# Triangular inverses of a delta-rule recurrence: the levels up to 16 on VectorE instead of TensorE, and 16 convolution taps on TensorE

## Chip, cores and metric

One Trainium2 chip, one program on 8 cores: four sequences, two cores for each, and each core computes one half of a sequence. The metric is the device time of the slowest core in microseconds, the median of several runs. An engine is one of TensorE (matrix products and transposes through it, called PE in the profile), VectorE (DVE), ScalarE (ACT), GpSimd (POOL) and SyncE (SP, which issues transfers here).

## The reference, cut to what matters

Two decoder layers follow one another. The change touches the first block alone, `L0_attn`, a gated delta rule with two causal convolutions beside it, whose results a small router mixes:

```python
q = silu(dw_causal_conv(x @ Wq, conv_q_w)); k = ...; v = ...        # 4 heads of 64
T = tril(-(kb @ k^T), -1)                                           # kb = beta * k, per head
for i in range(1, c): T[i, :i] += T[i] @ T[:, :i]                   # T := (I - T)^-1 - I
T = T + eye(c);  u = T @ v;  w = T @ kb
scan: u_i = u - w @ S;  o_i = q @ S + tril(q @ k^T) @ u_i;  S = S + k^T @ u_i
local_out = dw_causal_conv(v, local_w)      # 7 taps per channel
mid_out   = dw_causal_conv(v, mid_w)        # 25 taps per channel
outs = [local_out, mid_out, o, v]           # then features, router, mix, norm, Wo
```

Behind it come cross attention, a ternary feed-forward block, attention over a bank of 2048 keys, a second cross attention and a tiled spline block.

## The kernel before

Everything that is changed stands in `delta_attention` (from line 307), in two programs of it that run one behind the other: the projections (from line 357: x by the weights, the short convolutions, silu) and the recurrence (from line 608).

A core holds its own half of a sequence, 512 tokens, as four tiles of 128, and computes the first half too (the "prefix") as far as it needs the state S. `own` is 0 for the prefix and 1 for the core's own half; `j` counts the two pairs of tiles of a half, `t` all eight tiles ("passes"). The reference's chunk is 32 tokens; the kernel takes a whole tile of 128 as a chunk, which gives the same result.

The inverse of the 128x128 unit triangle of each tile and head (16 of them per half, in `T_pre` and `T_own`) is built by doubling. Diagonal blocks of size s are inverted, then two neighbours are joined into one of 2s: the lower left block is T2 times A times T1. A level is these steps for each pair of tiles; the number after the name is the line where it is defined:

- GpSimd `take_KU` (984) gathers the columns of the second blocks of A (`KU`, made by `take_kk`), ScalarE `take_T` (855; its copy stands in 857) those of T.
- TensorE `products` (684) multiplies A by the first blocks, `turn_T` (671) transposes the second blocks.
- ScalarE `take_P` (864) and `take_U` (879) copy both out of PSUM.
- TensorE `corrections` (693) multiplies them.
- VectorE `grow` (1085) merges the result into T with a mask (`copy_predicated`, mask `pairs`). In the last two levels (s = 32, 64) it is ScalarE's `grow_blocks` (871) instead.

Before the first level T is the identity (a copy made by GpSimd in the projections, line 381), and `start_T` (1075) on VectorE puts in the entries next to the diagonal, which is level s = 1. The six levels s = 2 to 64 then run on TensorE:

```python
LEVELS = [1, 2, 4, 8, 16, 32, 64]     # line 71
NL = len(LEVELS) - 1                  # line 531, levels of a half on TensorE
ND_L = LEVELS.index(32) - 1           # line 533, those merged by VectorE
```

Beside the levels stands work that is tucked in between the products of a level and its corrections, in an order written out by hand for each engine (TensorE's from line 768). In the prefix levels: turning k, q and v (`turn_qk`, `turn_v`), turning the normalised k and q back (`turn_back`), and the products k k^T and q k^T of the own half (`products_of`, 654). In the own levels: transposing the finished T (`turn_all`), the values w and u (`values`, 701) and the first steps of the state S (`less_wS`, `state`; VectorE's sum is `next_S`, 1091). `mask_kq` (1080) masks q k^T on VectorE and signals `am`, for which TensorE waits ahead of the own levels (line 787). Behind the levels come the last four passes: `less_wS(t)`, `state(t)`, `outputs(t)` and, behind `outputs` of passes 4 and 5, `turn_branch`, which transposes the results of the two convolutions and waits for the semaphore `br_r`.

The convolutions are 64 taps (7 and 25 taps, each for two chunks of 128 channels). A tap is one VectorE instruction over 128x512: `branch = v * w + branch` (`conv`, 1044). VectorE's order (from line 1098 on) has so many of them between two waits of the levels, by numbers such as `conv(7 if n == 0 else 10 if n == 1 else 5 if n < ND_L else 7)`; the last one signals `br_r`. Every engine's `Steps` (line 79) lets an instruction wait until the one before it, or the one before that (`lag=1`), is done. The engines meet by semaphores alone; there is no scheduler.

Loads: `conv_loads` are issued by GpSimd at the start of the projections, `delta_loads` (among them `localw`, `midw`) by SyncE. SyncE also loads the ternary weights, once `br_r` is set (line 611).

Several names are views of one buffer, and the trace prints the buffer: `vT`, the input of the convolutions, is `ywq`; the second blocks of A lie in `kT` and those of T in `qT`; u of the prefix lies in `W_pre`, that of the own half in `O`; `PS` is PSUM.

## Time and profile before

| what | value |
|---|---|
| three runs | 496.76, 500.2 and 513.34 us; median 500.2 us |
| the profiled execution | 493.56 us |
| its span on the slowest core | 491.8 us (the eight cores: 488.2 to 491.8) |
| mean clock granted to TensorE, slowest core | 0.908 of full |
| recurrence within the span | 44.9 to 170.6 us |

The profiled execution is one run, recorded on its slowest core; the span is what lies between its first and last instruction there, and 1.8 us of the 493.56 lie around it. Times within the trace are us from the start of the span. In a row of the timeline the first number is where an instruction (or a row of like ones, with their count) starts, the second how long it takes until the last one ends, and a number in brackets the idle time of the engine ahead of it, with what ended that. TensorE's clock has two levels in the records, 0.5 and 1.0.

### The profile page before, as it was taken

The numbers are of one execution on the slowest core, as the hardware profiler recorded it, in microseconds if no ns is written. First come the engines' busy times: TensorE is split into PE (matmuls) and PEld (weight loads), VectorE is DVE, ScalarE is ACT, GpSimd is POOL, SyncE is SP. The second block draws the span as 40 slices with busy tenths as digits, with TensorE's granted clock in tenths as the row PEclk, the third lists the DMA queues.
The fourth block names the chain that finished last, engine by engine and source line by source line (L and its number), as shares of the span: only waits on it lengthen the run. The fifth ranks groups of instructions, "written<-read, shape, count | busy, mean of one in ns | idle before, by whom it ended". The sixth has DMA issues, their size and how long they took to land.

```text
span 491.8 us, 7187 instructions; the slowest of 8 cores (488.2 to 491.8 us)
## 1 busy us (share of the span) xinstructions
PE 406.6 (83%) x2391; PEld 325.0 (66%) x2393; DVE 315.7 (64%) x823; ACT 237.7 (48%) x651; POOL 64.1 (13%) x74
## 2 busy tenths in 40 slices
PE   2994789999989799978799788899999986995850
PEld 1463678889987458864678257588888875874520
DVE  0586696788975957454857997638511435477567
ACT  1566778784864242235577645122222574880200
POOL 8000256231207500001001100000000000001000
PEclk9987999999999955978899999999999998899585
DMA  7530000000022055632000041400000000000001
GB/s 177 157 136 3 0 1 2 2 1 1 2 75 98 0 143 125 162 114 82 1 1 2 0 173 32 140 0 2 1 1 0 1 0 1 2 0 1 0 1 43
DMA packets 22950, 20.71 MB, mean 42 GB/s; under 512 B 10635, under 2 KB 21400, under 8 KB 22400
## 3 DMA queue, kind: packets, MB, share of 16 engines
q1 hardware_dynamic: 22784, 20.23, 13.6%
q0 software_dynamic: 128, 0.02, 0.3%
q8 instruction: 19, 0.31, 0.3%
q14 instruction: 19, 0.16, 0.1%
HBM read 19.68 MB, written 0.56 MB: 41 GB/s over the span
## 4 chain that ended last, share of the span: by engine, by line
PE 33%; DVE 13%; ACT 7%; issue 3%; ACTq 0%; DVEq 0%
PE PS L2034 6%; PE PS L2041 6%; PE PS L1562 5%; PE PS L1544 3%; ACT sc L1572 2%; PE PS L2122 2%; PE PS L1998 2%; PE PS L2499 2%; PE PS L2114 1%; PE PS L295 1%; DVE sc L1608 1%; PE PS L1675 1%; PE PS L1553 1%; PE PS L1837 1%; PE PS L2012 1%
## 5 line engine op out<-in xcount | busy, mean ns | idle before, releaser
L1054 DVE SCALAR_TENSOR_TENSOR branch<-ywq,midw,branch 128x512 f32<-128x512 f32 x48 | 36.0, 815 | 0.1
L2034 PE MATMUL PS<-bias,bk 128*128 128x256 f32 x128 | 32.8, 381 | 1.5 <-ACT bias L301 1.5
L2041 PE MATMUL PS<-bv,xvw 128*128 128x256 f32 x128 | 32.5, 379 | 0.0
L2075 ACT ACTIVATE xvw<-PS 128x256 f32<-128x256 f32 x32 | 12.3, 384 | 40.8 <-PE PS L2034 40.7
L989 POOL COPY kT<-KU 128x512 f32<-128x512 f32 x24 | 19.6, 819 | 82.6 <-ACT KU L862 44.6
L1572 ACT ACTIVATE sc<-PS,minus_max,rq 128x78 f32<-128x78 f32 x64 | 25.7, 433 | 5.4 <-DVE minus_max L1601 5.3
L2034 PEld LDWEIGHTS PS<-bias,bk 128*128 128x128 f32 x128 | 24.0, 190 | 5.1 <-ACT bias L301 2.0
L2041 PEld LDWEIGHTS PS<-bv,xvw 128*128 128x128 f32 x128 | 24.3, 190 | 3.4
L2391 POOL TENSOR_TENSOR resid<-xa,bet 128x512 f32<-128x512 f32 x2 | 2.5, 1270 | 176.2 <-DVE xa L253 176.2
L1562 PE MATMUL PS<-xvw,pT 128*128 128x256 f32 x80 | 20.5, 411 | 0.2 <-ACT pT L1580 0.2
L1562 PE MATMUL PS<-O,pT 128*128 128x256 f32 x80 | 19.8, 401 | 0.2 <-ACT pT L1580 0.2
L1562 PEld LDWEIGHTS PS<-xvw,pT 128*128 128x128 f32 x80 | 15.9, 206 | 3.5 <-issue 1.2
L1562 PEld LDWEIGHTS PS<-O,pT 128*128 128x128 f32 x80 | 16.0, 205 | 2.6 <-issue 0.4
L478 DVE SCALAR_TENSOR_TENSOR acckv<-rawkv,convw,acckv 128x512 f32<-128x512 f32 x24 | 16.1, 746 | 2.2 <-ACT acckv L445 2.1
L689 PE MATMUL PS<-T_pre,kT 128*128 128x128 f32 x96 | 13.2, 280 | 4.7 <-POOL kT L989 2.1
L2122 PE MATMUL PS<-xT,ywq 128*128 128x256 f32 x64 | 15.3, 387 | 1.5 <-ACT xT L301 1.5
L301 ACT ACTIVATE xT<-PS 128x512 f32<-128x512 f32 x8 | 4.8, 597 | 23.4 <-PE PS L295 23.4
L1553 PE MATMUL PS<-ident,sc 128*128 128x128 f32 x80 | 11.6, 287 | 4.8 <-DVE sc L1608 4.7
L1572 ACT ACTIVATE sc<-sc,minus_max 128x77 f32<-128x77 f32 x32 | 11.0, 348 | 9.4 <-DVE minus_max L1594 9.3
L674 PE MATMUL PS<-ident,qT 128*128 128x128 f32 x96 | 14.6, 275 | 1.0 <-ACT qT L857 1.0
L689 PEld LDWEIGHTS PS<-T_pre,kT 128*128 128x128 f32 x96 | 11.7, 191 | 5.7 <-POOL kT L989 3.8
L1580 ACT ACTIVATE pT<-PS 128x512 f32<-128x512 f32 (+1 forms) x24 | 11.2, 526 | 8.6 <-PE PS L1553 8.5
(450 smaller groups left out, 1050.4 us busy)
## 6 DMA issues: line engine op xcount, KB each, us to landing
bk<-in_L_xattn_Wkv SPq DMA_DIRECT2D x1, 2048.0 KB
bv<-in_L_attn_k SPq DMA_DIRECT2D x1, 2048.0 KB, 11.3
bk<-in_L_attn_kT SPq DMA_DIRECT2D x1, 2048.0 KB, 8.2
bv<-in_L_attn_v SPq DMA_DIRECT2D x1, 2048.0 KB, 9.8
bias<-biasrow SPq DMA_DIRECT2D x16, 77.0 KB, 2.8
ywq<-in_L_ffn_w1T SPq DMA_DIRECT2D x1, 1024.0 KB, 6.0
ywo<-in_L_ffn_w2T SPq DMA_DIRECT2D x1, 1024.0 KB, 8.7
ywq<-in_L_xattn_Wq SPq DMA_DIRECT2D x1, 1024.0 KB, 6.2
```

What stands on the lines that cost most here:

```text
L478: do(dve.scalar_tensor_tensor(acc_of(o, own), raw_of(o, own, k), convw[:, o, k:k + 1], acc_of(o, own), ALU.mult, ALU.add), convd if k == K ...
L674: m = pe.transpose(PS[:, NB * own + 2 * j, q * P:(q + 1) * P], Tsec[:, j, q * P:(q + 1) * P], ident[:, :])
L689: m = pe.matmul(PS[:, NB * own + 2 * j + 1, q * P:(q + 1) * P].rearrange("p (h n s) -> p h n s", h=2, s=s), KUsec[:, j, q * P:(q + 1) * P] ...
L989: do(pool.tensor_copy(KUsec[:, j, :].rearrange("p (h n s) -> p h n s", h=2 * H, s=LEVELS[n + 1]), seconds_of(all_heads(KU, own, j), LEVELS ...
L1054: do(dve.scalar_tensor_tensor(dst, v, by, dst, ALU.mult, ALU.add), br_r if job == len(taps) - 1 else None, lag=1)
L1544: m = pe.matmul(PS[:, bank, first * KP:(first + 2) * KP], lhs, rhs, start=True, stop=True)
L1553: m = pe.transpose(PS[:, 4 + n, k % 4 * P:(k % 4 + 1) * P], sc[:, b % 2, :, :].rearrange("p h m -> p (h m)")[:, k * P:(k + 1) * P], ident[ ...
L1562: m = pe.matmul(PS[:, 7, 0:D], pT[:, k, :], self.valued[:, k, :], start=k == 0, stop=k == KC - 1)
L1572: do(act.activation(sc[:, b % 2, s, 0:self.keys], src, ACT.Exp, bias=nm[:, b % 2, s:s + 1], scale=1.0 if self.rq is None else self.rq[:, b ...
L2034: m = pe.matmul(PS[:, 4 + k % 2, 0:W], bk[:, c, n * P:(n + 1) * P], xsT[:, c, half * W:(half + 1) * W], start=c == 0, stop=c == ND - 1)
L2041: m = pe.matmul(PS[:, 6 * half + i, 0:D], gl[:, k % 3, i * P:(i + 1) * P], bv[:, n, :], start=n == 0, stop=n == BC - 1)
L2122: m = pe.matmul(PS[:, base + 1 + j % 3, o % 2 * W:(o % 2 + 1) * W], ywq[:, c, o * P:(o + 1) * P], xT[:, c, half * W:(half + 1) * W], start ...
```

## The change

Diagonal blocks of 16 are inverted on VectorE, and only s = 16, 32, 64 stay on TensorE: three levels for each half in place of six. 16 of the 64 taps (mid_w, taps 0 to 15 of channel chunk 0) become matrix products on TensorE with diagonal weights. The constants, and the weights that GpSimd makes in the projections where it made the identity for `T_own`:

```diff
-LEVELS = [1, 2, 4, 8, 16, 32, 64]
+LEVELS = [16, 32, 64]
+BLK = 16
+QD = 32
+PE_TAPS = 16
...
+        conv_loads += [(midw[:, :, :], chunks(A["L0_attn_mid_w"]))]
...
+                tapw = T_own[:, :, :].rearrange("p t n -> p (t n)").rearrange("p (k n) -> p k n", k=PE_TAPS)
...
-                            for m in (T_pre, T_own):
-                                do(pool.tensor_copy(m[:, :, :].rearrange("p t (h n) -> p (t h) n", h=H), rows(ident[:, :], NB * H)), lag=1)
+                            do(pool.memset(T_pre[:, :, :], 0.0), lag=1)
+                            pool.wait_ge(conv_in, 16 * len(conv_loads))
+                            for k in range(PE_TAPS):
+                                do(pool.tensor_scalar(tapw[:, k, :], ident[:, :], midw[:, 0, k:k + 1], None, ALU.mult), lag=1)
```

The inverse: ScalarE copies the diagonal 32x32 blocks of k k^T out of PSUM into a scratch (`blocks_out`). VectorE transposes them in 32x32 squares, so that each partition holds a whole 16x16 block, picks the half of the rows by a mask (`halves`), inverts the blocks by doubling (s = 1 by a copy, s = 2, 4, 8 by products and sums), transposes back, and VectorE and ScalarE (`place`) write the blocks into T, two quadrants of 32 partitions each:

```diff
+                        def blocks_out(own):
+                            act.wait_ge(gp, of_pair(own, NJ - 1))
+                            if own:
+                                act.wait_ge(sqr, 3 * NJ)
+                            for q in range(P // QD):
+                                r = slice(QD * q, QD * q + QD)
+                                dst = scratch_of(own)[r, 0:QD * BLK].rearrange("p (c u i) -> p i u c", u=2, i=NB * H)
...
+                                do(act.activation(dst, src, ACT.Copy), ex_r, lag=1)
...
+                        def solve(own):
...
+                            dve.wait_ge(ex_r, 4 * (own + 1))
+                            do(dve.transpose(O, Y))
...
+                            do(dve.tensor_scalar(Nv, by_row[:, :, 0, :], halves[:, 0:1], None, ALU.mult))
+                            do(dve.scalar_tensor_tensor(Nv, by_row[:, :, 1, :], halves[:, 1:2], Nv, ALU.mult, ALU.add))
+                            do(dve.tensor_copy(tile_of(T, 1, (2 * (BLK + 1), BLK // 2)), tile_of(N, 1, (2 * (BLK + 1), BLK // 2))))
+                            for s in (2, 4, 8):
+                                n, step = BLK // (2 * s), 2 * s * (BLK + 1)
+                                for p in range(n) if s < 8 else (0,):
...
+                                    do(dve.tensor_tensor(prod, tile_of(N, at + s, (0, s), (1, s), (BLK, s)), tile_of(T, at, (BLK, s), (0, s), (1, s)), ALU.mult), lag=0 if p == n - 1 else n - 1)
+                                do(dve.tensor_reduce(X_[:, 0:n * s * s], tmp[:, 0:n * s ** 3].rearrange("p (x k) -> p x k", k=s), X, ALU.add))
...
+                            do(dve.transpose(flat[:, 0:512], tile_of(T, 0, (BLK, BLK), (0, 2), (1, BLK))), zt_r)
+                            if own:
+                                dve.wait_ge(tz, 1)
+                            for q in range(2, 4):
+                                for u_ in range(2):
+                                    do(dve.tensor_scalar(placed(own, q, u_), solved(own, q, u_), halves[QD * q:QD * q + QD, u_:u_ + 1], None, ALU.mult), t0d, lag=1)
```

The taps on TensorE gather in PSUM bank 7; ScalarE copies the sum into `branch`, and VectorE adds the other nine taps of that chunk to it:

```diff
+                        def mid_taps(ks):
+                            for k in ks:
+                                m = pe.matmul(PS[:, TAP_BANK, :], tapw[:, k, :], window(0, k, KM), start=k == 0, stop=k == PE_TAPS - 1)
...
+                        def take_taps():
+                            act.wait_ge(tp_p, 1)
+                            do(act.activation(branch[:, 1, 0, :], PS[:, TAP_BANK, :], ACT.Copy), tp_c, lag=1)
```

k, q and v are turned separately now, own k is scaled on VectorE (`scale_k`) and own -k made on GpSimd (`minus_own`); GpSimd clears `T_own` once the taps are made. The order of TensorE, and of VectorE behind the prefix's start:

```diff
+                        turn_k(0)
+                        turn_k(1)
+                        mid_taps(range(0, 2))
+                        turn_back_k(0)
+                        mid_taps(range(2, 4))
+                        products_of(0, False, gp)
+                        turn_q()
+                        mid_taps(range(4, 10))
+                        turn_v(0)
+                        mid_taps(range(10, PE_TAPS))
+                        turn_v(1)
                         for n in range(NL):
...
+                            if n == 0:
+                                turn_back_k(1)
...
+                                turn_back_q()
...
+                            if n == 1:
+                                products_of(1, False, gp)
+                        products_of(1, True, kqm)
+                        turn_all(0)
...
                             if n == 1:
                                 values(0)
-                            if n > 2:
-                                less_wS(n - 2)
+                            if n == 2:
+                                state(0)
...
+                            else:
+                                solve(1)
+                                mask_kq(0)
+                                mask_kq(1)
                         for n in range(NL):
-                            conv(7 if n == 0 else 10 if n == 1 else 5 if n < ND_L else 7)
+                            conv((4, 6, 6)[n])
...
+                        next_S(0)
+                        conv(4)
+                        next_S(1)
+                        conv(4)
+                        next_S(2)
+                        conv(3)
+                        next_S(3)
                         conv(len(taps))
```

Behind the own levels TensorE has `less_wS(1)`, `turn_all(1)`, `state(1)`, `values(1)`, `less_wS(2)`, `state(2)`, `start_u(4)`, `less_wS(3)`, `state(3)`, `start_u(5)`, and then the last four passes as before. The first product of a level s = 16 of the own half waits for `am`. SyncE's load of the ternary weights waits for `t0` besides `br_r`.

How the instructions stand on TensorE at the start of the recurrence, before (from the turning back of the prefix's k to the first products of the second level, s = 4):

```order
L649 MATMUL PS<-ident,kt 128x128 x8
L667 MATMUL PS<-U,kn 128x128 x16
L689 MATMUL PS<-T_pre,kT 128x128 x4
L674 MATMUL PS<-ident,qT 128x128 x4
L689 MATMUL PS<-T_pre,kT 128x128 x4
L674 MATMUL PS<-ident,qT 128x128 x4
L698 MATMUL PS<-W_pre,U 128x128 x8
L689 MATMUL PS<-T_pre,kT 128x128 x4
L674 MATMUL PS<-ident,qT 128x128 x4
L689 MATMUL PS<-T_pre,kT 128x128 x4
L674 MATMUL PS<-ident,qT 128x128 x4
L637 MATMUL PS<-ident,ywq 128x128 x8
```

and now (from the turning of k, lines 662, to the first turn of level 16; `ywq,T_own` with 512 columns are the taps):

```order
L662 MATMUL PS<-ident,kT 128x128 x16
L692 MATMUL PS<-ywq,T_own 128x512 x2
L703 MATMUL PS<-ident,kt 128x128 x8
L692 MATMUL PS<-ywq,T_own 128x512 x2
L730 MATMUL PS<-U,kn 128x128 x16
L672 MATMUL PS<-ident,qT 128x128 x8
L692 MATMUL PS<-ywq,T_own 128x512 x6
L687 MATMUL PS<-ident,ywq 128x128 x8
L692 MATMUL PS<-ywq,T_own 128x512 x6
L687 MATMUL PS<-ident,ywq 128x128 x8
L754 MATMUL PS<-T_pre,kT 128x128 x4
L737 MATMUL PS<-ident,qT 128x128 x4
```

Two levels with what was tucked into them have gone from in front, and sixteen products stand between the turns; the last six and the own v stand between the prefix's v and the first level.

VectorE at the start of the own half, before (from the first masks to the second level's merges):

```order
L1052 TENSOR_SCALAR branch<-ywq,midw 128x512 x2
L1083 TENSOR_TENSOR aT<-PS,maskI 128x4x128 x2
L1054 SCALAR_TENSOR_TENSOR branch<-ywq,midw,branch 128x512 x3
L1083 TENSOR_TENSOR aT<-PS,maskI 128x4x128 x2
L1054 SCALAR_TENSOR_TENSOR branch<-ywq,midw,branch 128x512 x7
L1089 COPY_PREDICATED T_own<-pairs,PS 128x256x2 x2
L1054 SCALAR_TENSOR_TENSOR branch<-ywq,midw,branch 128x512 x10
L1089 COPY_PREDICATED T_own<-pairs,PS 128x128x4 x2
```

and now (the end of the own `solve`, its scratch in `ywo`, the four placements, the masks and the first taps):

```order
L1218 TENSOR_TENSOR ywo<-ywo 128x512
L1219 TENSOR_REDUCE ywo<-ywo 128x64
L1223 TENSOR_TENSOR ywo<-ywo 128x512
L1224 TENSOR_REDUCE ywo<-ywo 128x8x8
L1225 STREAM_TRANSPOSE ywo<-ywo 128x512
L1230 TENSOR_SCALAR T_own<-ywo,halves 32x2x8x16 x4
L1235 TENSOR_TENSOR aT<-PS,maskI 128x4x128 x4
L1167 SCALAR_TENSOR_TENSOR branch<-ywq,midw,branch 128x512
L1167 SCALAR_TENSOR_TENSOR branch<-ywq,localw,branch 128x512
```

The masks stood between taps within the prefix's last level; now they stand behind the whole second inverse, and no tap is left between the prefix's second level and them.

VectorE at the end of the taps, before (from the own level 8 on):

```order
L1089 COPY_PREDICATED T_own<-pairs,PS 128x64x8 x2
L1096 TENSOR_TENSOR S<-S,PS 64x2x64 x2
L1054 SCALAR_TENSOR_TENSOR branch<-ywq,midw,branch 128x512 x5
L1089 COPY_PREDICATED T_own<-pairs,PS 128x32x16 x2
L1096 TENSOR_TENSOR S<-S,PS 64x2x64 x2
L1054 SCALAR_TENSOR_TENSOR branch<-ywq,midw,branch 128x512 x7
L1096 TENSOR_TENSOR S<-S,PS 64x2x64 x2
L1054 SCALAR_TENSOR_TENSOR branch<-ywq,midw,branch 128x512 x7
L1096 TENSOR_TENSOR S<-S,PS 64x2x64 x2
L1054 SCALAR_TENSOR_TENSOR branch<-ywq,midw,branch 128x512 x4
L1145 TENSOR_REDUCE sm<-O 128x4x4
```

and now (from the sum of S behind pass 1):

```order
L1248 TENSOR_TENSOR S<-S,PS 64x2x64 x2
L1167 SCALAR_TENSOR_TENSOR branch<-ywq,midw,branch 128x512
L1167 SCALAR_TENSOR_TENSOR branch<-ywq,localw,branch 128x512
L1167 SCALAR_TENSOR_TENSOR branch<-ywq,midw,branch 128x512 x2
L1248 TENSOR_TENSOR S<-S,PS 64x2x64 x2
L1167 SCALAR_TENSOR_TENSOR branch<-ywq,midw,branch 128x512 x3
L1248 TENSOR_TENSOR S<-S,PS 64x2x64 x2
L1167 SCALAR_TENSOR_TENSOR branch<-ywq,midw,branch 128x512 x15
L1294 TENSOR_REDUCE sm<-O 128x4x4
L1294 TENSOR_REDUCE s_<-T_pre 128x4x4
L1248 TENSOR_TENSOR S<-S,PS 64x2x64 x2
```

The taps behind the S of pass 3 were 4 and are 15; the sums of v and the S of pass 4 stand behind them in both orders.

## Rows read from the trace of the kernel before

**Rows 1.** The page, part 1: busy us of each engine (share of the span) xinstructions.

```profile
PE 406.6 (83%) x2391; PEld 325.0 (66%) x2393; DVE 315.7 (64%) x823; ACT 237.7 (48%) x651; POOL 64.1 (13%) x74
```

**Rows 2.** Windows: stretch, its length, busy us of each engine, PEclk, DMA share, GB/s.

```profile
121.10:138.60 17.50, 16.80 (x146) 16.34 (x146) 17.25 (x28) 14.49 (x33) 3.45 (x4) 1.00 0.01 2
```

**Rows 3.** Timeline, TensorE: start us, us, line, operation; where levels begin (own from 105).

```profile
77.34 1.13 PE L689 MATMUL PS<-T_pre,kT 128*128 128x128 f32 x8
...
105.17 1.13 PE L689 MATMUL PS<-T_own,kT 128*128 128x128 f32 x8 [0.66 <-DVE T_own L1089]
...
115.58 1.13 PE L689 MATMUL PS<-T_own,kT 128*128 128x128 f32 x8
...
121.14 1.08 PE L689 MATMUL PS<-T_own,kT 128*128 128x128 f32 x8
...
138.60 1.91 PE L681 MATMUL PS<-ident,T_own 128*128 128x128 f32 x16
```

**Rows 4.** Timeline, VectorE's last taps and what stands behind them.

```profile
134.26 4.72 DVE L1054 SCALAR_TENSOR_TENSOR branch<-ywq,midw,branch 128x512 f32<-128x512 f32 x7
...
142.31 1.21 DVE L1145 TENSOR_REDUCE sm<-O 128x16 f32<-128x1024 f32 x1
...
148.08 0.60 DVE L1096 TENSOR_TENSOR S<-S,PS 64x128 f32<-64x128 f32 x2 [3.44 <-PE PS L736]
...
149.10 1.04 PE L760 MATMUL PS<-ident,branch 128*128 128x128 f32 x8
...
149.98 0.61 PE L728 MATMUL PS<-S,kT 128*128 128x128 f32 x4
...
170.43 0.20 DVE L1187 TENSOR_SCALAR F<-s_ 128x64 f32<-128x64 f32 x1
```

**Rows 5.** Timeline, prices: ScalarE's four copies, two small steps, four 128x512 products.

```profile
54.68 2.06 ACT L862 ACTIVATE KU<-PS 128x512 f32<-128x512 f32 x4 [1.40 <-PE PS L667]
...
65.76 0.19 DVE L112 SCALAR_TENSOR_TENSOR ss<-ss 128x32 f32<-128x32 f32 x1
...
65.87 0.18 DVE L113 SCALAR_TENSOR_TENSOR ss<-ss 128x32 f32<-128x32 f32 x1
...
159.42 3.65 PE L766 MATMUL PS<-xT,rw 128*125 128x512 f32 x8
```

**Rows 6.** Groups of VectorE by form: busy us, mean ns | idle before.

```profile
L1083 DVE TENSOR_TENSOR aT<-PS,maskI 128x512 f32<-128x512 f32 x4 | 2.6, 681 | 2.9 <-PE PS L667 2.9
...
L1769 DVE TENSOR_SCALAR small<-small 128x256 f32<-128x256 f32 x4 | 1.0, 283 | 0.0
...
L1472 DVE COPY msb<-ms 128x512 f32<-128x512 f32 x2 | 0.9, 426 | 0.1
```

**Rows 7.** Timeline, merges into T in short and in longer pieces.

```profile
61.25 2.60 DVE L1089 COPY_PREDICATED T_pre<-pairs,PS 128x512 f32<-128x512 int32 x2 [1.61 <-PE PS L698]
...
67.60 0.72 DVE L1089 COPY_PREDICATED T_pre<-pairs,PS 128x512 f32<-128x512 int32 x1
...
82.15 1.31 DVE L1078 COPY_PREDICATED T_own<-pairs,PS 128x256 f32<-128x256 int32 x2 [2.39 <-ACT KU L862]
```

**Rows 8.** Line 857 (`take_T`), durations ns min/median/max.

```profile
L857 ACT ACTIVATE qT<-T_pre x12: 616/631/678, 56.8 to 92.3; 128x512 f32<-128x512 f32 x12
```

**Rows 9.** Windows, columns as in rows 2: TensorE's clock.

```profile
43.00:49.60 6.60, 4.67 (x22) 4.70 (x23) 3.32 (x11) 4.41 (x8) 0.00 (x0) 0.50 0.02 4
...
49.60:171.00 121.40, 107.31 (x920) 96.25 (x918) 96.64 (x155) 81.64 (x175) 45.15 (x52) 1.00 0.06 18
...
172.20:197.00 24.80, 24.49 (x79) 17.07 (x80) 15.45 (x31) 8.87 (x17) 1.17 (x1) 0.52 0.52 137
```

**Rows 10.** Timeline, TensorE behind idle time.

```profile
44.93 1.94 PE L624 MATMUL PS<-ident,kT 128*128 128x128 f32 x8 [7.09 <-PEq L357]
...
70.48 1.16 PE L689 MATMUL PS<-T_pre,kT 128*128 128x128 f32 x8 [2.09 <-POOL kT L989]
...
171.18 0.60 PE L1270 MATMUL PS<-ident,F 128*56 128x128 f32 x4 [2.03 <-PEq L608]
```

393 lines of the change are left out of this document (229 added, 164 removed).

## The prediction, written before the changed kernel was run

> **What bounds the kernel now.** I read the page's busy times first: TensorE 83% of the span, VectorE 64% [rows 1]. Then the busy time by stage: in the last own levels, 121.1 to 138.6, TensorE is busy 16.80 of 17.5 us and VectorE 17.25, so both are full there [rows 2]. The change touches the recurrence alone, which runs from 44.9 to 170.6 us; what stands behind it is the same in both kernels. A doubling level is a ring. TensorE multiplies and turns, ScalarE copies out, TensorE corrects, VectorE (or ScalarE) merges into T, and nothing of the next level can start before. So I read the timeline next, where each level begins [rows 3]: an own level is 5.6 us when nothing is tucked in (115.58 to 121.14), and 10.4 when `values(0)` is (105.17 to 115.58). Last I read the end of the recurrence on VectorE [rows 4]: its last tap of the convolutions ends at 142.3, before TensorE wants the branches at 149.1, so the taps are just hidden. VectorE then waits 3.44 us.
>
> The sum is made against the profiled execution's own time, 493.56 us, which is 1.3% below the median of the three runs, 500.2; I carry the difference over to the median.
>
> **What goes.** Three of six levels in each half: s = 2, 4, 8. The first product of level 16 stands at 77.34 for the prefix; for the own half at 121.14 [rows 3]. 16 of 64 taps leave VectorE, 16 x 0.68 = 10.9 us (4.72/7 in [rows 4]).
>
> **What comes, up to the prefix levels.** `kk` is made at 55.9, some 0.4 later than now, since VectorE squares own k and clears the unit blocks ahead of `minus_back`. `blocks_out` is four ScalarE copies, as `take_kk` is: 2.1 us [rows 5], so 58.0. Then `solve` on VectorE, each step waiting for the one before:
> two 32x32 transposes of 512 columns, an operation that this trace does not have: between 0.43 (a plain copy of that size) and 0.68 (a product of two operands, one element at a time) [rows 6]; I take the upper row, 1.4 for both, since a transpose has to walk the data one by one. Three small steps of 256, 256 and 8 columns, 0.28 [rows 6] for the first and somewhat more for one with two operands: 0.95. Level 2: eight products of 8 columns and two sums. Small operations start 0.11 apart where they don't wait, and last 0.2 with their wait [rows 5], so 1.25. Level 4, with 64 columns each: 1.45. Level 8: two products and two sums of 512 columns at 0.68 [rows 6], 2.75. Gaps 0.45. Four placements of 256 columns at 0.28 and up [rows 6], 1.25. Sum 9.5 us, so T_pre is whole at 67.5.
> By the Trainium skill (Vector Engine (DVE) Microarchitecture Reference, "The reshape front-end and per-opcode configuration") the transpose sustains one element per cycle and lane; by it the two would be at the upper end of my bounds, as taken.
> Beside this TensorE does its 16 taps. A 128x512 fp32 product is 0.91 (3.65 us for four; each shows as two records) [rows 5], 14.6 in all; four are done before `kk`, which costs nothing, and twelve with both `turn_v` fill TensorE from 55.9 to 69.5, the last wait being for ScalarE's copy of the tap bank. So the prefix levels start at 69.5, by TensorE, and `solve(0)` has 2 us to spare. Against 77.34: 7.8 us gained.
>
> **Prefix levels and the second solve.** A level is 5.0 without additions (5.56 less the 0.6 of `state` in it, [rows 3]). Level 16 with the eight turns of `turn_back_k(1)` 6.0; level 32 with `turn_back_q` and the sixteen products of the own `kk` 8.1; so level 64 starts at 83.6. There `blocks_out(1)` stands on ScalarE ahead of `take_P`: 85.7. `solve(1)` 9.5: 95.2. Behind it in VectorE's queue are the four masks of `kq`, 0.68 each [rows 6]: 97.8. The own level 16 waits for these (`am`), so it starts at 97.8. Today that level starts at 121.14, but the three levels before it carry `turn_all(0)`, `values(0)` and the first steps of S, of which only `turn_all(0)` is done by then in the new order.
>
> **Own levels and tail.** 5.0, 10.4 with `values(0)`, and 5.8 (a third of 121.14 to 138.60) [rows 3]: 119.0, against 138.6. Then `less_wS(1)`, `turn_all(1)` and its copies: `values(1)` at 123.2; two more steps of S at 2.5 us each; S of pass 4 stands at 130.4. All this is 15 us ahead of now. But VectorE has by then issued only 33 of its 48 taps. The last 15 stand behind `next_S(3)`: 15 x 0.68 = 10.2, so the branches are ready at 140.6, and TensorE stands still from about 134 on in `turn_branch(0)`. Behind the taps VectorE has the two sums of v (2.4) and `next_S(4)` (0.6) [rows 4]; `less_wS(5)` waits for that: 143.7. Now it starts at 149.98 [rows 4]. From there to the end of the recurrence, 170.63, the program is unchanged and held by TensorE's order: 20.65. So 164.4 without two more costs: 6.2 us gained. The wait that takes the levels' place is VectorE's queue of taps.
>
> **First cost: narrow pieces.** A merge that writes T in pieces of two floats (level 2) takes 2.60 us for two, one in pieces of four and more 0.72; 256 elements written to every second float take 1.31 for two, nearly as long as 512 dense ones [rows 7]. So an element in a short piece costs up to twice: 0.58 more per 512. `blocks_out` writes single floats 128 bytes apart (4 x 0.58), the products of levels 4 and 8 read 64 bytes apart (1.5), the placements read 128 bytes apart (1.1): 4.9 per half at most, nothing at least. ScalarE's `take_T` reads in pieces of two floats at level 2 and of 64 at the last, and takes 616 to 678 ns over all of them [rows 8], so reads may be nearly free; I take a third, 1.6. In the prefix half it is hidden in the 2 us to spare, in the own half it counts whole: 1.6 (bounds 0 and, over both, 7.8).
> The Trainium skill (SBUF — State Buffer, "cachelines") has a rule that speaks against this change: every access that leaves a 16-byte line pays, and up to four fp32 of stride are free. By it all three places pay in full and the gain of 6.2 is gone. The merges in [rows 7] agree with it for writes; ScalarE's reads don't.
>
> **Second cost: TensorE's clock.** It is 1.00, that is 2.4 GHz, in all of 49.6 to 171, and 0.50 (1.2 GHz) from 43 to 49.6 [rows 9], where work began behind 7.09 us in which TensorE did nothing [rows 10]; eight transposes took 1.94 there, against 1.04 at full clock [rows 4]. It was 0.52 from 172.2 to 197, behind 2.03 us of idling; 2.09 us at 70.48, within the recurrence, did not lower it [rows 9, 10]. The change makes two such holes: about 5 us ahead of the own level 16 (from 94.7, while `solve(1)` and the masks run) and 6.5 us in `turn_branch(0)`. The clock came back 4.7 us after work began at 44.93. In the first hole's wake 5 us of TensorE work are on the path: about 2.0 lost. In the second one's wake `turn_branch` is covered by the sums of v, and 1.0 is lost. Bounds: nothing, and 5.
>
> Sum: -6.2 + 1.6 + 3.0 = -1.6 us. The profiled execution would be 492.0, the median 498.6.
>
> **At no cost, with its cover.** POOL's 16 scaled diagonals in the projection stage stand where a copy of the identity did, and behind them POOL has nothing up to the recurrence; uncovered they would cost some us at its start. The `mid_w` load moves from SP's to POOL's queue behind four small ones; if it landed after the first projection, ScalarE's first scaled copy would wait by so much. Clearing T_own on POOL stands between two `take_KU`, while TensorE is at its last taps. SP's load of the ternary weights waits for `br_r`, 1.8 us earlier than now, and in addition for `t0`, which is long set; its reader is in the next block, 29 us on.
>
> **Rivals.** (1) All pieces cheap and the clock stays up: -6.2, to -8 where the transposes take 0.43 and POOL, which has fewer copies, disturbs VectorE less. For it: ScalarE's cheap reads, and the hole at 70.48 that did no harm. Against: 5 and 6.5 us are longer than the 2.03 that came ahead of a fall. Median 492 to 494. (2) The other side: the second solve is the bound. Blocks out, solve and masks are one chain on which nothing else runs, at full price 2.1+9.5+4.9+2.7 = 19.2 us; the clock falls in the hole and both costs are whole: -6.2+7.8+5 = +6.6, median 507. It decides from 6 us of total excess on. Against it: only writes are shown dear. (3) The stretch at 0.52 behind the recurrence, 172.2 to 197, with TensorE full [rows 9], falls otherwise. Ahead of it the program is the same as now, so I don't expect it; were it at full clock, about 12 us would go: faster by 2.7%, median 487.
>
> **How the numbers follow.** Forecast (-5 to +3) 0.55, rival 1 0.19, rival 2 0.20, rival 3 0.06. A measurement of this kernel tells about 2% from no change, 10 us. Rival 3 and a quarter of rival 1 with the scatter of the runs (496.8 to 513.3) give 0.11 for faster; half of rival 2 gives 0.10 for slower; 0.79 within. The range, 489 to 508, takes in rivals 1 and 2 with 2 us of scatter.
>
> **What would show it.** Right: prefix products of level 16 at 69 to 70 us; a `solve` of 9 to 13 us on VectorE; own level 16 at 98 to 101; 15 taps back to back after `next_S(3)`; TensorE waiting for them some 6 us. The forecast is wrong in its mechanism with taps ending before TensorE has done `outputs(4)`; solves over 15 us; full clock behind both holes; or a clock behind 171 that differs.

## The result, and the profile after

The changed kernel takes 507.74 us (median of four runs, 506.04 to 510.96) against 498.48 of the kernel before on the same chips: a ratio of 1.0219, with a 95% interval from 1.0167 to 1.0271. It is slower by about 11 us. In some executions of any of the kernels a part of the cores runs some per cent longer at a lower granted clock, and the ratios here and below leave these executions out; the traces of c2 and d2 are of such ones, but their recurrence is no longer on those cores than on the others. I had forecast 498.6 and no change that a measurement can tell; the time lies within my range, and the sign is that of rival 2.

The profiled execution took 507.69 us. The page's busy times, against [rows 1]:

```profile
PE 410.0 (81%) x2185; PEld 318.4 (63%) x2185; DVE 314.8 (62%) x866; ACT 226.4 (45%) x610; POOL 63.7 (13%) x79
```

Only TensorE is busy for longer, by 3.4 us, and with fewer instructions; VectorE's, ScalarE's and GpSimd's busy times fell. The time is longer by waiting, and by slower matmuls within TensorE's busy time, as the clock shows below. Where it lies, the timeline of TensorE tells, in the columns of [rows 3]:

```profile
73.94 0.78 PE L687 MATMUL PS<-ident,ywq 128*128 128x128 f32 x4 [4.35 <-ACT branch L927]
74.51 1.92 PE L754 MATMUL PS<-T_pre,kT 128*128 128x128 f32 x8
...
81.64 1.13 PE L754 MATMUL PS<-T_pre,kT 128*128 128x128 f32 x8
...
89.11 1.16 PE L754 MATMUL PS<-T_pre,kT 128*128 128x128 f32 x8
...
94.98 3.58 PE L763 MATMUL PS<-W_pre,U 128*128 128x128 f32 x16 [2.95 <-ACT U L972]
...
109.65 2.05 PE L754 MATMUL PS<-T_own,kT 128*128 128x128 f32 x8 [3.50 <-ACT T_own L945]
...
117.13 1.13 PE L754 MATMUL PS<-T_own,kT 128*128 128x128 f32 x8
...
127.56 1.13 PE L754 MATMUL PS<-T_own,kT 128*128 128x128 f32 x8
...
154.77 1.97 PE L821 MATMUL PS<-ident,branch 128*128 128x128 f32 x8 [6.79 <-DVE branch L1167]
...
157.75 1.19 PE L789 MATMUL PS<-S,kT 128*128 128x128 f32 x4 [1.01 <-DVE S L1248]
...
182.42 0.60 PE L1419 MATMUL PS<-ident,F 128*56 128x128 f32 x4 [2.03 <-PEq L646]
```

The prefix level 16 starts at 74.51, 2.8 us earlier than before, and the own level 16 at 109.65, 11.5 earlier. The brackets give four long waits: 4.35 for ScalarE's copy of the taps, 2.95 for ScalarE again, 3.50 for ScalarE's placement of T_own, and 6.79 for VectorE's last taps. `less_wS(5)` starts at 157.75, 7.8 later than before [rows 4]. The last row stood at 171.18 [rows 10]: 11.2 later, of which 0.5 is the later start of the recurrence. From there to the next block both kernels need the same 44.1 us. The slowest core's span is 14.1 us longer, so 2.9 of them lie still further on, where the program is the same; on cores 0 to 3 of this execution what follows the recurrence takes 319.1 to 320.7 us, as before (319.7 to 320.7), on cores 4 to 7 323.1 to 323.5. Why is not shown.

ScalarE's timeline; L937 is `blocks_out`, L945 `place`, L927 `take_taps`, L977 `take_all(0)`:

```profile
56.48 4.22 ACT L937 ACTIVATE U<-PS 32x512 f32<-32x512 f32 x4 [3.12 <-PE PS L730]
...
70.53 2.73 ACT L945 ACTIVATE T_pre<-U,halves 32x256 f32<-32x256 f32 x4 [4.80 <-DVE U L1225]
73.29 0.60 ACT L927 ACTIVATE branch<-PS 128x512 f32<-128x512 f32 x1
...
89.27 4.22 ACT L937 ACTIVATE ywo<-PS 32x512 f32<-32x512 f32 x4 [0.51 <-PE PS L730]
...
104.60 0.60 ACT L977 ACTIVATE U<-PS 128x512 f32<-128x512 f32 x1 [3.26 <-PE PS L744]
105.37 1.58 ACT L977 ACTIVATE U<-PS 128x512 f32<-128x512 f32 x3 [0.17 <-PE PS L744]
106.82 2.73 ACT L945 ACTIVATE T_own<-ywo,halves 32x256 f32<-32x256 f32 x4
```

`blocks_out` takes 4.22 us for four copies, where dense ones took 2.06 [rows 5]. The copy of the taps was possible from about 69 on and stands behind `place(0)`, which waits for the solve; the own v's second turn on TensorE waits for that copy. `place(1)` stands behind `take_all(0)`, and that waits for TensorE. VectorE:

```profile
60.83 0.71 DVE L1207 STREAM_TRANSPOSE U<-U 128x512 f32<-128x512 f32 x1 [4.71 <-ACT U L937]
...
66.19 1.01 DVE L1218 TENSOR_TENSOR U<-U 128x512 f32<-128x512 f32 x1
67.24 0.69 DVE L1219 TENSOR_REDUCE U<-U 128x64 f32<-128x512 f32 x1
...
70.47 1.91 DVE L1230 TENSOR_SCALAR T_pre<-U,halves 32x256 f32<-32x256 f32 x4
...
105.31 2.48 DVE L1235 TENSOR_TENSOR aT<-PS,maskI 128x512 f32<-128x512 f32 x4
...
144.56 10.15 DVE L1167 SCALAR_TENSOR_TENSOR branch<-ywq,midw,branch 128x512 f32<-128x512 f32 x15
```

A solve is 11.55 us (60.83 to 72.38) and 11.68 in the own half (93.60 to 105.28). In the own half the placements alone take 2.65 us, with GpSimd at work beside them. The masks end at 107.79, yet the own level 16 starts 1.9 later: ScalarE's `place(1)` ends last, at 109.55. The 15 taps take 10.15 us. The clock (windows, columns of [rows 2]), which was 1.00 in all of 49.6 to 171 [rows 9]:

```profile
74.00:77.00 3.00, 3.00 (x16) 3.00 (x17) 2.60 (x12) 2.48 (x6) 0.44 (x1) 0.56 0.00 0
...
94.00:98.60 4.60, 3.58 (x16) 3.39 (x16) 4.18 (x21) 2.73 (x6) 0.00 (x0) 0.63 0.00 0
98.60:110.00 11.40, 6.00 (x50) 5.59 (x51) 11.16 (x17) 7.78 (x14) 4.17 (x6) 0.78 0.01 1
110.00:115.00 5.00, 5.00 (x25) 5.00 (x25) 0.44 (x1) 2.76 (x7) 1.22 (x2) 0.50 0.00 0
115.00:149.00 34.00, 30.45 (x281) 28.28 (x280) 25.71 (x42) 17.85 (x40) 1.58 (x2) 1.00 0.01 1
149.00:165.00 16.00, 9.22 (x42) 8.85 (x43) 13.35 (x21) 3.63 (x8) 5.86 (x6) 0.62 0.44 131
```

Behind each of the holes TensorE works for some microseconds at 1.2 GHz, half of the full 2.4. The own level 16 lies wholly in such a stretch: eight products take 2.05 and 1.92 there, 1.13 in the level behind it.

### The profile page after: what moved, and what is told of

Same layout as the page of the kernel before. It is cut to its first block, busy times and chain, and to the rows that moved or that the text cites. A ratio compares the mean times of both kernels' runs of the same rounds, so it can differ in the third digit from the quotient of the medians.

```text
span 505.9 us, 6724 instructions; the slowest of 8 cores (498.8 to 505.9 us)
## 1 busy us (share of the span) xinstructions
PE 410.0 (81%) x2185; PEld 318.4 (63%) x2185; DVE 314.8 (62%) x866; ACT 226.4 (45%) x610; POOL 63.7 (13%) x79
## 4 chain that ended last, share of the span: by engine, by line
PE 32%; DVE 13%; ACT 6%; issue 3%; ACTq 0%; DVEq 0%
PE PS L2183 6%; PE PS L2190 6%; PE PS L1711 4%; ACT sc L1721 3%; PE PS L1693 2%; PE PS L2271 2%; PE PS L2147 2%; PE PS L2648 2%; DVE sc L1757 1%; PE PS L2263 1%; PE PS L301 1%; PE PS L1824 1%; PE PS L1702 1%; PE PS L1986 1%; PE PS L2161 1%
## 5 line engine op out<-in xcount | busy, mean ns | idle before, releaser
L2183 PE MATMUL PS<-bias,bk 128*128 128x256 f32 x128 | 34.2, 394 | 1.5 <-ACT bias L307 1.5
L2190 PE MATMUL PS<-bv,xvw 128*128 128x256 f32 x128 | 33.7, 390 | 0.0
L1167 DVE SCALAR_TENSOR_TENSOR branch<-ywq,midw,branch 128x512 f32<-128x512 f32 x33 | 23.2, 745 | 0.2
L1711 PE MATMUL PS<-O,pT 128*128 128x256 f32 x80 | 18.3, 380 | 0.2 <-ACT pT L1729 0.2
L1090 POOL COPY kT<-KU 128x512 f32<-128x512 f32 x12 | 8.5, 715 | 71.6 <-ACT KU L953 51.5
L1693 PE MATMUL PS<-O,hidden 128*128 128x160 f32 x64 | 14.0, 386 | 3.3 <-ACT spare L1724 2.5
L1711 PEld LDWEIGHTS PS<-O,pT 128*128 128x128 f32 x80 | 14.8, 190 | 2.2 <-issue 0.4
L2233 DVE TENSOR_TENSOR xb<-xa,PS 128x512 f32<-128x512 f32 x2 | 1.4, 688 | 23.7 <-PE PS L2190 23.7
L1693 PEld LDWEIGHTS PS<-O,hidden 128*128 128x128 f32 x64 | 12.6, 255 | 4.5 <-ACT spare L1724 3.5
L692 PE MATMUL PS<-ywq,T_own 128*128 128x512 f32 x32 | 15.2, 618 | 0.0
```

The source lines that it names most:

```text
L692: m = pe.matmul(PS[:, TAP_BANK, :], tapw[:, k, :], window(0, k, KM), start=k == 0, stop=k == PE_TAPS - 1)
L1167: do(dve.scalar_tensor_tensor(dst, v, by, dst, ALU.mult, ALU.add), br_r if job == len(taps) - 1 else None, lag=0 if same else 1)
L1693: m = pe.matmul(PS[:, bank, first * KP:(first + 2) * KP], lhs, rhs, start=True, stop=True)
L1711: m = pe.matmul(PS[:, 7, 0:D], pT[:, k, :], self.valued[:, k, :], start=k == 0, stop=k == KC - 1)
L2183: m = pe.matmul(PS[:, 4 + k % 2, 0:W], bk[:, c, n * P:(n + 1) * P], xsT[:, c, half * W:(half + 1) * W], start=c == 0, stop=c == ND - 1)
L2190: m = pe.matmul(PS[:, 6 * half + i, 0:D], gl[:, k % 3, i * P:(i + 1) * P], bv[:, n, :], start=n == 0, stop=n == BC - 1)
```

## The experiments

As a finer measure than the whole time I use the length of the recurrence on each core, from the start of its first turn of k to the start of the first turn of F (the rows at 44.93 and 171.18 in [rows 10]), and take the median of the eight cores; the expectations quote it for the slowest core. The ratio is that of the kernel to the kernel before, in runs beside each other.

| kernel | recurrence, us | ratio (95%) |
|---|---|---|
| before | 126.0 | 1 |
| changed | 137.0 | 1.0219 (1.0167 to 1.0271) |
| a1 taps early | 125.0 | 0.9992 (0.9961 to 1.0024) |
| a2 ScalarE's order | 132.1 | 1.0105 (1.0042 to 1.0167) |
| a3 dense writes | 130.1 | 1.0084 (1.0046 to 1.0121) |
| a4 TensorE kept busy | 130.6 | 1.0081 (1.0049 to 1.0113) |
| a5 no levels in solve | 129.6 | 1.0080 (1.0051 to 1.0109) |
| b1 = a1 + a2 + a3 | 126.3 | 1.0036 (0.9992 to 1.0081) |
| b2 = b1, kept busy | 127.3 | 1.0003 (0.9973 to 1.0034) |
| b3 = b1, all taps on VectorE | 129.6 | none |
| c1 = b1, taps behind the merges, T_own cleared later | 115.7 | 0.9826 (0.9789 to 0.9864) |
| c2 = c1, kept busy, masks by pair | 118.8 | none |
| d1 = c1, masks by pair | 115.7 | 0.9839 (0.9787 to 0.9890) |
| d2 = d1, kept busy | 116.0 | none |

Where the table says none there is no ratio, and the kernel is judged by its trace alone.

**a1, the taps.**

```diff
-                                conv(0 if n == 0 else 4)
+                                conv(3 if n == 0 else 5)
...
+                                conv(8)
                                 solve(1)
...
-                            conv((4, 6, 6)[n])
+                            conv((12, 12, 6)[n])
```

> The changed kernel with VectorE's 48 taps put into its idle stretches (before the second solve and in the own levels 16 and 32), so that none is left behind the last S of the prefix. Theory 1 (the 15 taps behind next_S(3) bound the end, 6.79 us of TensorE's wait in turn_branch(0), and the clock falls behind that wait): less_wS(5) comes at about 149.5 of the trace in place of 157.75, TensorE's clock stays at 1.00 to the end of the recurrence, and the kernel is 10 to 12 us faster than the changed one, near the kernel before (ratio to before about 1.00). Rival (the second solve is the bound and the taps only filled time behind it; taps in the own levels delay the merges): at most 3 us faster than the changed kernel.

Measured: 12.0 us less, more than the whole loss of 11.0, with nothing moved but VectorE's taps. On TensorE:

```profile
148.33 1.04 PE L821 MATMUL PS<-ident,branch 128*128 128x128 f32 x8
149.21 0.61 PE L789 MATMUL PS<-S,kT 128*128 128x128 f32 x4
```

`less_wS(5)` comes at 149.21, without a wait, and the clock is 1.00 from 116 to 168. Counted from the first turn of k on the two traced cores, `less_wS(5)` comes 6.9 us earlier and what follows it is 3.5 shorter (21.2 us in place of 24.7), by the clock. In the changed kernel the taps bound the tail; the rival falls.

**a2, ScalarE's order.**

```diff
+                        take_taps()
                         place(0)
-                        take_taps()
...
+                        place(1)
                         take_all(0)
-                        place(1)
```

> The changed kernel with ScalarE's order turned at two places: take_taps ahead of place(0), place(1) ahead of take_all(0). Theory: in each half ScalarE's queue, not VectorE's masks, ends last ahead of level 16. The prefix level 16 starts at about 73.3 (was 74.51), the own one at about 106.5 (was 109.65), by the masks; 3 us faster than the changed kernel. Rival (masks and placements on VectorE hold it anyway): under 1 us.

Measured: 5.0 us less, more than I gave it. The own level 16 waits for VectorE's masks now:

```profile
70.89 2.05 PE L754 MATMUL PS<-T_pre,kT 128*128 128x128 f32 x8 [2.81 <-ACT T_pre L945]
...
104.21 1.85 PE L754 MATMUL PS<-T_own,kT 128*128 128x128 f32 x8 [1.97 <-DVE aT L1235]
```

This core began its recurrence 2.5 us earlier than the changed kernel's, so the two starts are 1.2 and 3.0 earlier as counted from there. The rest of this core's 4.4 us came by the clock: the own level 16 takes 6.65 us in place of 7.48, and the tail is 0.5 shorter. On three other cores that level takes 5.0 us, and the recurrence 130.5 to 130.8.

**a3, dense writes.**

```diff
-                                dst = ....rearrange("p (c u i) -> p i u c", u=2, i=NB * H)
+                                dst = ....rearrange("p (c u i) -> p u c i", u=2, i=NB * H)
-                                src = ....rearrange("p i (u c) -> p i u c", u=2)
+                                src = ....rearrange("p i (u c) -> p u c i", u=2)
```

> blocks_out writes the scratch in runs of 16 floats and reads PSUM at a stride of 128 floats, where it read runs and wrote single floats 128 bytes apart; the same data at the same places. If the write stride is the price (4.22 us for four copies against 2.06 dense), the four take 2.1 us and each half is 2.1 us shorter, 4 us in all. If any stride is as dear, reading too, they stay at 4.2 and nothing changes. If a copy over 32 partitions were dear by itself, also nothing.

The same line's instructions (durations in ns: least, median, most), first in the changed kernel, then in a3:

```profile
L937 ACT ACTIVATE U<-PS x4: 1025/1030/1059, 56.5 to 59.7; 32x512 f32<-32x512 f32 x4
```

```profile
L937 ACT ACTIVATE U<-PS x4: 586/587/589, 57.0 to 58.8; 32x512 f32<-32x512 f32 x4
```

The write in single floats was the whole price: 1,030 ns against 587. Reading PSUM at a stride of 512 bytes costs nothing, and neither does a copy over 32 partitions in place of 128 (a dense one over 128 takes 0.60 us in these traces). The four take 2.42 us, 1.8 less in each half. The recurrence lost 6.9, not 3.6. On the two traced cores 1.8 went ahead of the prefix level 32. TensorE's hole ahead of the prefix level 16 is shorter and the clock stays up there (its products take 1.06 in place of 1.92), but this gained nothing more: TensorE then waits 1.78 us for VectorE's merges, and the level takes 7.3 us where it took 7.1. Another 3.8 went between the prefix's level 64 and the own level 16, where corrections, products of q and `turn_all(0)` take 6.5 us in place of 9.3; the own level 16 is 0.8 shorter and the tail 0.5.

**a4, TensorE kept busy.**

```diff
+                                    for _ in range(34):
+                                        pe.transpose(PS[:, 5, 0:P], ident[:, :], ident[:, :])
                                     pe.wait_ge(tp_c, 1)
...
+                        keep_busy(18, 2)
                         products_of(1, True, kqm)
                         turn_all(0)
+                        pe.wait_ge(ucl, 1)
+                        keep_busy(40, 0)
...
                             outputs(t)
+                            if b == 0:
+                                keep_busy(55, NB)
```

(and 24 more in the last `turn_T` of the prefix)

> The changed kernel with 171 extra 128x128 transposes of the identity on TensorE, in the five stretches where it idles (ahead of the own v's second turn, twice behind the prefix's level 64, behind turn_all(0), ahead of turn_branch(0)); their results are not used. Theory 2 (the clock's fall behind the holes costs about 1.6 us in the prefix level 16, 1.9 between the prefix's end and the own level 16, 2.7 in the own level 16 and 3.5 behind turn_branch(0)): the clock stays at 1.00 from 50 to the end of the recurrence and the kernel is 7 to 10 us faster than the changed one, though it does more. Rival (the clock is a by-product; the waits are on VectorE and ScalarE and end when they end): 0 to 3 us faster, or slower.

Measured: 6.4 us less with 171 instructions more. So the clock is a cause of its own. The windows of a4 on its slowest core, core 5, the first up to the end of the extra work, the second behind `turn_branch(0)`, and the second again on core 2:

```profile
49.60:148.00 98.40, 92.56 (x784) 80.76 (x783) 76.17 (x158) 61.02 (x115) 21.45 (x25) 1.00 0.01 1
...
152.00:158.00 6.00, 6.00 (x32) 6.00 (x32) 3.90 (x7) 1.51 (x4) 3.63 (x4) 0.52 0.88 291
```

```profile
152.00:158.00 6.00, 5.84 (x42) 4.68 (x40) 4.22 (x8) 2.85 (x7) 5.58 (x6) 1.00 0.88 281
```

The tail's share was won on two cores of eight. On all of them, behind the extra 55, TensorE waited 0.77 or 0.78 us, did `turn_branch(0)` in 1.09 and waited 1.88 or 1.89 for VectorE's S. `less_wS(5)` behind that, on core 5 and on core 2:

```profile
151.17 1.19 PE L792 MATMUL PS<-S,kT 128*128 128x128 f32 x4 [1.88 <-DVE S L1260]
```

```profile
151.49 0.68 PE L792 MATMUL PS<-S,kT 128*128 128x128 f32 x4 [1.88 <-DVE S L1260]
```

On six cores the clock was at half again from about there, and the recurrence takes 130.5 to 130.8 us; on cores 2 and 4 it stayed at 1.00, at the same waits, and the recurrence takes 127.6 and 127.7. From `less_wS(5)` to the first turn of F the kernel before takes 21.2 us, the changed one 23.1 to 24.7, a4 23.3 to 23.6 on the six cores and 20.5 on the two. So the clock costs the changed kernel 9.4 us in all (137.0 against 127.6), 3.0 of them at the tail. With the clock held up throughout, it would still be 1.6 us behind the kernel before.

**a5, solve without its levels.** The levels s = 2, 4 and 8 are left out of `solve`, so T is not the inverse and the output differs.

> The changed kernel with the levels s = 2, 4 and 8 left out of solve (products and sums on VectorE; so T is not the inverse and the output differs), 6.9 us less per half. If solve is the chain in both halves: 13.8 us less between the first turn of k and the first turn of F (123), and more by the clock. By my reading of the trace it is the chain in the prefix only down to TensorE's taps (4.9 us, and 1.6 by the clock), while in the own half place(1) waits on ScalarE behind take_all(0) for TensorE's turn_all(0), so that little is gained there: 8 us less in all (129).

Measured: 7.4 us less (129.6), by my reading of the trace and not 13.8 or more. From the prefix's level 64 to the own level 16 it needs 19.99 us on the traced core, the changed kernel 20.54:

```profile
83.77 1.16 PE L754 MATMUL PS<-T_pre,kT 128*128 128x128 f32 x8
...
103.76 1.13 PE L754 MATMUL PS<-T_own,kT 128*128 128x128 f32 x8 [3.52 <-issue]
```

With 6.9 us of VectorE's work gone, this stretch gained half a microsecond here, and 1.1 in the median of the cores (20.0 against 21.1). There the chain through ScalarE and TensorE (`take_kk(1)`, the products of q, `turn_all(0)`, `take_all(0)`, `place(1)`) is longer than solve and masks. It holds TensorE's work at the lower clock: a4, with the solve whole and the clock up, needs 18.7 to 18.8 us on all cores, and there `place(1)` ends 0.9 and the masks 0.2 us ahead of the level.

**b1, all three.**

> All three edits of a1, a2 and a3 together (taps early, ScalarE's order, dense writes of blocks_out). From the first turn of k to the first turn of F the kernel before takes 126.25 us, the changed one 136.97, a1 126.61, a2 132.54, a3 130.01. If the three costs were independent the sum would be 115; the dense writes and the order share the own half's wait for the masks, so I expect 117 to 119, and the kernel 1.5 to 2% faster than before. Rival (the taps, now early, delay the merges and masks once the second solve is earlier): 122 or more, no faster than before.

Measured: 126.3, and the rival is right. The three edits gained 12.0, 5.0 and 6.9 us alone and 10.8 together. The merges of the prefix level 16 (L1241) on VectorE, behind a tap:

```profile
81.69 1.08 DVE L1167 SCALAR_TENSOR_TENSOR branch<-ywq,midw,branch 128x512 f32<-128x512 f32 x1
82.69 1.30 DVE L1241 COPY_PREDICATED T_pre<-pairs,PS 128x512 f32<-128x512 int32 x2
```

and TensorE's wait for them, and for the own ones:

```profile
83.53 2.04 PE L754 MATMUL PS<-T_pre,kT 128*128 128x128 f32 x8 [4.58 <-DVE T_pre L1241]
...
120.30 1.13 PE L754 MATMUL PS<-T_own,kT 128*128 128x128 f32 x8 [2.53 <-DVE T_own L1241]
```

The products were ready earlier, but VectorE had the scaling of k, the factors of q and five taps ahead of the merge, and GpSimd's clearing of `T_own` ran beside the placements (3.14 us in place of 1.91). The idle stretches that a1 had filled were no longer there.

**b2, b1 kept busy.**

> b1 with 80 extra transposes of the identity on TensorE, put where it idles (behind the own v's turns, behind the prefix's last turn_T, behind the prefix's last corrections, behind turn_all(0)); results not used. If the clock still falls in b1 around the second solve, this gives 2 to 3 us (the q products, turn_all(0) and the own level 16 at full clock); if it doesn't fall there, nothing, or it is slower by what the extra transposes delay.

Measured: 127.3, a microsecond more than b1. The extra transposes behind `turn_all(0)` wait for the first copy of `take_all(0)`, and in this order ScalarE makes it late:

```profile
108.40 6.52 PE L831 MATMUL PS<-ident 128*128 128x128 f32 x32 [4.17 <-ACT U L986]
```

They began behind the hole that they were to fill, ran at half clock and held the own level 16 back to 114.76. This says nothing on the clock; the kernel was built wrongly for its question. c2 has the same fault (3.31 us of wait, then 4.4 to 5.8 of extra work).

**b3, all taps on VectorE.**

> b1 with all 64 taps on VectorE again (spread over its idle stretches: 18 before the second solve, 36 in the own levels, 10 between the S steps) and no taps on TensorE. Theory: TensorE's taps are hidden behind the first solve, and VectorE needs 10.6 us more, most of it in stretches where it waits; TensorE's hole beside the first solve grows to some 10 us, so the prefix level 16 runs at half clock: 2 to 5 us slower than b1. Rival (the taps on TensorE were worth their 10.6 us): 8 us slower or more. Other rival (they were worth nothing): within 1 us of b1.

Measured: 129.6, 3.4 us more than b1. TensorE's wait ahead of the prefix level 16 is 7.07 us and the level's first products take 2.04. So 16 taps on TensorE are worth 3.4 us in that order, a third of VectorE's 10.6 for them.

**c1, the taps behind the merges.**

```diff
-                        unit_blocks(1)
-                        conv(2)
                         for n in range(NL):
                             if n < ND_L:
-                                conv(0 if n == 0 else 4)
                                 for j in range(NJ):
                                     grow(0, n, j)
+                                if n == 0:
+                                    unit_blocks(1)
+                                conv(5 if n == 0 else 5)
...
-                            conv((4, 6, 6)[n])
+                            conv((6, 13, 8)[n])
```

with a2 and a3; 4, 4 and 3 taps between the S steps as in the changed kernel; GpSimd clears `T_own` behind its second `take_KU`.

> b1 left TensorE 4.58 us idle ahead of the prefix level 32 and 2.53 ahead of the own level 32, each time for VectorE's merges, which stood behind taps. Here: no tap ahead of the merges of the prefix level 16 and 6 (not 12) ahead of the own ones, 5 and 5 behind the merges of the prefix levels, 13 and 8 in the own levels 32 and 64, and 4, 4 and 3 between the S steps; GpSimd clears T_own after its second take_KU, so not beside the four placements. If the merges behind taps were what b1 lost: 115 to 117 us from the first turn of k to the first turn of F (b1 126.55, before 126.25), and the kernel about 2% faster than before. If something else takes the time that the earlier levels set free: 122 or more.

Measured: 115.7 us, 10.3 less than before, and a ratio of 0.9826: this version beats both kernels. Its cores fall in two groups, five at 115.6 or 115.7 and three at 118.6. The second products of the prefix level 16 and the first of the own level 16 on a core of each, core 0 and core 2:

```profile
73.30 1.06 PE L754 MATMUL PS<-T_pre,kT 128*128 128x128 f32 x8
...
102.35 1.13 PE L754 MATMUL PS<-T_own,kT 128*128 128x128 f32 x8 [3.08 <-DVE aT L1235]
```

```profile
72.75 1.92 PE L754 MATMUL PS<-T_pre,kT 128*128 128x128 f32 x8
...
102.93 1.97 PE L754 MATMUL PS<-T_own,kT 128*128 128x128 f32 x8 [4.56 <-DVE aT L1235]
```

On core 0 the clock fell once, in the products of q (3.50 us against 2.14), where there is slack, and was up again for the own level. On core 2 it fell twice: within the prefix level 16, behind a wait of 2.03 us (2.02 on core 0, where it did not fall), and in the own level 16. Each costs about 1.4 us. The same program, the same holes within 1.5 us, and 3 us of difference.

Against b1 two things changed, the taps' places and the clearing. The prefix level 16 starts 26.55 us after the first turn of k, in b1 26.62, so the placements undisturbed (1.62 us in place of 3.14) gave nothing there by themselves; VectorE reached its next work 1.5 us sooner by them.

**c2, c1 kept busy and masks by pair.**

> c1, and the first products of the own level 16 wait for the masks of their own pair of tiles alone, and 62 extra transposes of the identity on TensorE where it idles (results not used). The first is worth up to 1.2 us, the second what the clock still loses around the second solve: 1 to 3 us below c1. If the clock does not fall there in c1, within 1 us of it.

Measured: 118.8, worse than c1 by the fault of b2.

**d1, masks by pair.**

```diff
-                                pe.wait_ge(am, NJ) if own else pe.wait_ge(vt_c, of_pair(0, j))
+                                pe.wait_ge(am, j + 1) if own else pe.wait_ge(vt_c, of_pair(0, j))
```

> c1, and the first products of the own level 16 wait for the masks of their own pair of tiles alone, not of both. In c1 the masks end last ahead of that level (3.1 to 4.6 us of TensorE's wait, by aT). If they are all that holds it: up to 1.2 us less from the first turn of k to the first turn of F (c1 115.7, median of the cores). Rival: ScalarE's take_T stands behind take_all(0) and holds turn_T anyway, so that under 0.5 us comes of it.

Measured: 115.7, as c1. The rival is right: the first products start 1.2 us earlier, but `turn_T` then waits 0.96 us for `take_T` behind `take_all(0)`.

**d2, d1 with the extra work in front of turn_all(0).**

> d1 with 24 extra transposes of the identity on TensorE between the products of q and turn_all(0) (results not used), where nothing waits for TensorE. In b2 and c2 the extra ones stood behind a wait for take_all(0), which ScalarE does late in this order, and delayed the own level 16 by 2 to 3 us. If that was why they lost, this is not slower than d1, and on the cores where c1's own level 16 ran at half clock (118.6 against 115.7) 2 to 3 us are gone. If the extra work itself costs: slower than d1 on all cores.

Measured: 115.8 to 116.9 on all eight cores, where d1 has 115.6 to 119.4. The spread shrank from 3.8 us to 1.1 and the best cores lose 0.2 to 0.4: most of it was the clock's. Two groups remain, because the extra work stands behind the prefix level 16: on the three cores at 116.8 and 116.9 the clock fell in that level, as on core 2 of c1. The median is not better. The slowest core is 2.4 us earlier in this profile; whether the whole time gains by it stays open.

## Why the prediction went wrong

The recurrence ended at 181.9 in the trace; I had it at 164.4 and 4.6 for strides and clock. Step by step, measured against predicted:

| step | predicted | measured |
|---|---|---|
| `kk` made | 55.9 | 56.4 |
| `blocks_out`, each half | 2.1 | 4.2 |
| `solve`, each half | 9.5 | 11.6, 11.7 |
| T_pre whole | 67.5 | 73.3 |
| prefix level 16 | 69.5 | 74.5 |
| prefix level 64 | 83.6 | 89.1 |
| own level 16 | 97.8 | 109.65 |
| S of pass 4 | 130.4 | 144.5 |
| 15 taps | 10.2 | 10.15 |
| `less_wS(5)` | 143.7 | 157.75 |
| end | 164.4 | 181.9 |

**Right.** The mechanism of the tail: the wait that took the levels' place is VectorE's queue of taps, 6.79 us of TensorE's time where I had 6.5, and a1 shows it, with the clock's fall behind it, to be worth the whole loss. That fall I had priced at 1.0; what follows `less_wS(5)` took 24.1 us where I had 20.65. The transposes (0.71 each, 0.7 taken). `kk`, and the own levels 32 and 64.

**The step "solve(0) has 2 us to spare" failed.** Three terms of it were off. The stride: I took a third of the full price because ScalarE reads in short pieces at no cost [rows 8], and carried a rule on reads over to a write. `blocks_out` is a write, and my own rows had writes dear [rows 7]. By the full price blocks_out would have been 4.4; it is 4.22. The placements took 1.91 for 1.25 (2.65 in the own half), level 8 took 3.51 for 2.75 (its products 1.01 with reads 64 bytes apart, 0.68 for a dense tap), and the small steps 0.45 more. In all 8.7 us over both halves.
The Trainium skill (SBUF — State Buffer, "cachelines") was the better guide: an access that leaves a 16-byte line pays. The trace agrees in direction at all three places (a3 for the write; 1.01 against 0.68; 0.43 in the median for a placement of 256 columns in the prefix, against 0.35 for a step of that size with its reads in runs, though over 128 partitions), and I had set it at a third. Only the write paid nearly all of what I had called the full price, 2.2 of 2.3 us; the level-8 products paid 0.7.

**ScalarE's order was not in the sum.** I walked VectorE's chain to the masks and stopped. `place(0)` ends 0.9 us after VectorE's half, `take_taps` and a turn stand behind it for 1.2, and the own level 16 starts behind `place(1)`, 1.9 after the masks: 4.0 in all, and a2 gave back 5.0. The 1.9 belongs to the order and the clock together: `place(1)` stands behind `take_all(0)`, which waits for TensorE at the lower clock, and a4, with the same order and the clock up, starts that level 1.8 sooner. ScalarE's written order shows both; I had followed VectorE's and TensorE's to the end, and ScalarE's only up to `blocks_out`.

**The clock was sized from too few holes.** I named two and priced them at 3.0, at most 5. There were four: 4.35 us ahead of the own v's turn, 2.95 behind `blocks_out(1)`, those around `turn_all(0)`, and the one at the tail. a4 gives 6.4 us back in the median, and 9.4 on the two cores where the clock stays up at the tail as well. Much of it followed from the first two faults: a longer solve is a longer hole, and a hole can be paid twice, for itself and at half clock behind it. a3 shows this best, 3.6 us of copying gone and 6.9 us of time.

With the trace's start 0.5 later, these make the 17.5: 0.5, 8.7, 4.0, less the 2.0 that were to spare, and a rest of 6.3: 0.5 in the prefix levels, 2.3 from the own level 16 on and 3.5 at the tail, where the windows show the clock down. This counts the own half along VectorE's chain. In the changed kernel that chain ended 1.9 us before the other one, through ScalarE and TensorE, so how the 6.3 us of the own half ahead of its level 16 divide between `blocks_out`, solve, order and clock is not shown.

Rival 2 had the sign and nearly the time, 507. I gave it 0.20, "only writes are shown dear" being the argument against it. Its mechanism holds in part: the write was dear and the clock fell, but the second solve was not the bound (a5), and the taps at the tail, which are the forecast's own mechanism, are worth the whole loss (a1). So its time was partly luck.

Left open: why the clock falls on some cores and stays on others at the same waits, and how much of c1's gain over b1 is the clearing moved away from the placements, which was not tried alone.

## What to carry to other kernels

Work that fills another engine's gaps is worth what it hides only as long as the gaps are where they were: when a change moves a chain, put the filler anew, behind and not ahead of what the chain waits for. Here the taps early alone (a1) undid the loss of 2.2%; with ScalarE's order and the dense writes as well, b1 and c1 differ by where the taps stand and by one clearing, and that is 126.3 us against 115.7, no change against 1.7% faster. When a chain is moved to other engines, walk the queue of every engine that signals its end, and reckon that a hole which it leaves in TensorE may cost twice: as a wait, and as the clock that comes after it.
